# A four-layer model on one core: where GpSimd's clears and a spread run, how wide the rate products are, where the last bias is added

**Profiler page.** One profiled execution on the slowest core, in us unless ns is written; L12 is line 12 of the kernel. 1 busy time (PEld: TensorE's weight loads), 2 busy tenths in 40 slices (PEclk: granted clock), 3 DMA queues, 4 the chain that ended last, 5 costly groups with the idle time before them and its releaser, 6 DMA issues. The chain is left out here.

```text
span 3016.2 us, 43117 instructions
## 1 busy us (share of the span) xinstructions
PE 2854.5 (95%) x15612; PEld 1776.5 (59%) x15612; DVE 2171.2 (72%) x4488; ACT 1481.5 (49%) x2925; POOL 744.3 (25%) x614
## 2 busy tenths in 40 slices
PE   6999999999976999999999999999999978889798
PEld 3666666666644555555555555555555445456587
DVE  7888888888835877777777778777777366666655
ACT  3666666666651344444444444444444432444443
POOL 1000000000000244444344444444444410056200
PEclk7999999999997899999999999999999988855599
DMA  4121212121005011111011111011110010000000
GB/s 101 28 50 31 51 30 53 28 53 23 1 11 127 1 42 43 43 28 36 22 43 42 43 31 41 15 42 43 43 43 1 1 41 8 8 1 2 18 1 15
DMA packets 45619, 96.57 MB, mean 32 GB/s; under 512 B 13456, under 2 KB 33632, under 8 KB 37216
## 3 DMA queue, kind: packets, MB, share of 16 engines
q1 hardware_dynamic: 45408, 93.83, 13.7%
HBM read 35.87 MB, written 7.34 MB: 14 GB/s over the span
## 5 line engine op out<-in xcount | busy, mean ns | idle before, releaser
L1014 ACT ACTIVATE l1a_PT<-l1a_st 128x512 f32<-128x512 f32 x1024 | 596.6, 598 | 760.8 <-PE l1a_st L930 757.2
L1031 DVE TENSOR_REDUCE l1a_m<-l1a_aux 128x1 f32<-128x512 f32 x1024 | 667.9, 688 | 126.3 <-PE l1a_aux L892 124.4
L981 POOL TENSOR_TENSOR l1a_acc<-l1a_acc,l1a_PT 128x1024 f32<-128x1024 f32 x224 | 569.7, 2543 | 680.3 <-ACT l1a_PT L1014 680.3
L507 DVE TENSOR_REDUCE l0s_mquad<-l0s_mx 128x1 f32<-128x512 f32 x1024 | 635.5, 684 | 140.6 <-PE l0s_mx L387 140.6
L481 ACT ACTIVATE l0s_PT<-l0s_st 128x512 f32<-128x512 f32 x1024 | 528.9, 602 | 272.9 <-PE l0s_st L403 270.4
L943 PE MATMUL l1a_ov<-l1a_PT,l1a_V 128*64 128x512 f32 x2048 | 495.7, 605 | 0.0
L928 PE MATMUL l1a_st<-l1a_QA,l1a_KA 128*128 128x512 f32 x1024 | 447.4, 437 | 2.3 <-issue 2.3
L403 PE MATMUL l0s_st<-l_QS,l_KS 128*128 128x512 f32 x1024 | 437.9, 431 | 5.0 <-ACT l0s_PT L481 2.9
L387 PE MATMUL l0s_mx<-l_KS,l_QS 120*128 120x512 f32 x1024 | 417.0, 415 | 7.1 <-DMA l_QS<-qk_rows 7.0
L930 PE MATMUL l1a_st<-l1a_QB,l1a_KB 65*128 65x512 f32 x1024 | 406.1, 397 | 0.0
L892 PE MATMUL l1a_aux<-l1a_KA,l1a_QA 128*128 128x512 f32 x1024 | 398.5, 436 | 1.3 <-DVE l1a_lo L1043 0.8
(11 more groups left out here) (391 smaller groups left out, 2647.0 us busy)
## 6 DMA issues: line engine op xcount, KB each, us to landing
l1a_KA<-l1a_hi SPq DMA_DIRECT2D x32, 512.0 KB, 8.1
l_KS<-qk_rows SPq DMA_DIRECT2D x64, 192.0 KB
l_QS<-qk_rows SPq DMA_DIRECT2D x128, 96.0 KB
l1a_QA<-l1a_hi SPq DMA_DIRECT2D x16, 512.0 KB, 4.6
l1a_QA<-l1a_lo SPq DMA_DIRECT2D x16, 512.0 KB, 8.9
l1a_QB<-l1a_hi SPq DMA_DIRECT2D x16, 512.0 KB, 4.6
l1a_KB<-l1a_lo SPq DMA_DIRECT2D x16, 512.0 KB, 6.5
qk_rows<-l0s_hi SPq DMA_DIRECT2D x64, 64.0 KB, 5.0
```

The source lines that it names most:

```text
L507: nc.vector.tensor_reduce(mquad[:, u % 2, tile, g:g + 1], mx[:, n % MX0, :], axis=AX.X, op=ALU.max).then_inc(mx_free[n % MX0], 1)
L981: nc.gpsimd.tensor_tensor(acc[:, h % 2, 1, :], first, PT[:, g % PT_SLOTS, :], ALU.add).then_inc(added_pool, 1)
L1014: nc.scalar.activation(PT[:, g % PT_SLOTS, (u % 2) * CW:(u % 2 + 1) * CW], st[:, u % ST1, :], ACT.Exp, scale=1.0 / float(np.sqrt(HD1))).th ...
L1031: nc.vector.tensor_reduce(m4[:, b, q, c:c + 1], src, axis=AX.X, op=ALU.max).then_inc(aux_read, 1)
```

**Old kernel.**

| | us |
|---|---|
| median of 3 runs | 3012.32 |
| lowest and highest | 3011.58, 3017.68 |
| the profiled execution, its own time | 3017.96 |
| the profiled execution, span | 3016.2 |
| TensorE busy | 2854.5 (95%) |
| VectorE busy | 2171.2 (72%) |
| ScalarE busy | 1481.5 (49%) |
| GpSimd busy | 744.3 (25%) |
| mean granted TensorE clock | 0.934 |

**Computes.**

```python
def _L0_attn_ref(x, Wqkv, bqkv, Wo, bo):          # 16 heads of 8
    qkv = x @ Wqkv.T + bqkv                        # reshape(B, H, S, 3 * hd), split in q, k, v
    attn = jax.nn.softmax(jnp.einsum('bhsd,bhtd->bhst', q, k) * (1.0 / math.sqrt(hd)), axis=-1)
    return jnp.einsum('bhst,bhtd->bhsd', attn, v).reshape(B, S, D) @ Wo.T + bo

def _forward(hidden, ...):                         # layer 3 attention, chunks of 64 tokens
    k = _causal_dwconv(hidden @ Wk.T, ckw, ckb)    # v and q likewise, 4 taps
    alpha = (jax.nn.sigmoid(hidden @ aW.T + ab) * 0.1).mean(-1)
    eta = (jax.nn.sigmoid(hidden @ eW.T + eb) * 0.9 + 0.05).mean(-1)
    theta = (jax.nn.softplus(hidden @ tW.T + tb) * LR).mean(-1)
    # per chunk: clipped gradients g of the memory loss, then token by token
    #   Sm = eta * Sm - theta * g ;  Wm = (1 - alpha) * Wm + Sm
    ...
    gate = hidden @ gW.T + gb
    return out * gate

def _expert(x, w1, b1, w3, b3, w2, b2):            # layer 3 feed-forward: 8 experts, the best 2 per token, and a shared one
    h = jax.nn.silu((x @ w1 + b1) * (x @ w3 + b3))
    return h @ w2 + b2
```

**Change tried.**

- GpSimd's clears of `V` in the first attention wait for both semaphores of the normalization (`scaled_all`).
- In `l3_prepare` the identity is loaded first and on a semaphore of its own, and GpSimd's spread waits for that alone.
- The 16 rate products (each 32-bit, so two matmul instructions) write 128 equal columns instead of one; only the first of each is kept, as the next product overwrites the others from its own column on.
- In `l3_prepare` TensorE turns the keys before the last output gate, ScalarE does its last two moves, the copy of the chunk ends and the final Tanh before the last convolved block, and VectorE reduces the squared keys after the last key-query product.
- In `l3_ffn` the second weight is loaded last, on a semaphore of its own, for which TensorE waits before the down products; the shared bias is added to `X` in four pieces behind the multiplications of the first four units.

```diff
--- before.py
+++ after.py
@@ -242,6 +242,10 @@
                 pe.wait_ge(self.s["normed"], self.r * (NT - NC) + (TPC - 1) * c + i + 1)
             self.nc.tensor.transpose(tp[:, t // TPC, (t % TPC) * P:(t % TPC + 1) * P], xn[:, t, :],
                                      self.ident[:, :]).then_inc(self.s["transposed"], 1)
+
+    def scaled_all(self, engine):
+        engine.wait_ge(self.s["normed"], (self.r + 1) * (NT - NC))
+        engine.wait_ge(self.s["scaled"], (self.r + 1) * NC)
 
     def ready(self, engine, c):
         engine.wait_ge(self.s["copied"], self.r * NC + c + 1)
@@ -533,6 +537,7 @@
 
         @block.gpsimd
         def _(pool):
+            norm.scaled_all(pool)
             nc.gpsimd.memset(V[:, :, :, :], 0.0).then_inc(v_set, 1)
             pool.wait_ge(v_set, 1)
             nc.gpsimd.memset(V[:, :, :, HD0:HD0 + 1], 1.0).then_inc(v_set, 1)
@@ -1744,16 +1749,17 @@
         b2 = sb("b2", [E8, D])
         sb2 = sb("sb2", [P, D])
         expert_no = sb("expert_no", [P, E8])
-        loaded = W["loads"].stage(7)
+        loaded = W["loads"].stage(6)
+        w2_in = sem("w2_in")
 
         def load(sp):
             sp.dma_start(gw[:, :], W["L3_ffn_gate_w"]).then_inc(loaded.sem, 16)
             sp.dma_start(gb[:, :], row_of(W["L3_ffn_gate_b"]).broadcast_to([P, E8])).then_inc(loaded.sem, 16)
-            sp.dma_start(w2[:, :, :, :], W["L3_ffn_w2"]).then_inc(loaded.sem, 16)
             sp.dma_start(b13[:, :, :], W["L3_ffn_b13"]).then_inc(loaded.sem, 16)
             sp.dma_start(b2[:, :], W["L3_ffn_b2"]).then_inc(loaded.sem, 16)
             sp.dma_start(sb2[:, :], row_of(W["L3_ffn_sb2"]).broadcast_to([P, D])).then_inc(loaded.sem, 16)
             sp.dma_start(expert_no[:, :], row_of(W["expert_no"]).broadcast_to([P, E8])).then_inc(loaded.sem, 16)
+            sp.dma_start(w2[:, :, :, :], W["L3_ffn_w2"]).then_inc(w2_in, 16)
 
         xn = sb("xn", [P, NT, D])
         wh, wl = F["wh"], F["wl"]
@@ -1855,6 +1861,7 @@
                         last.then_inc(lg_full, 1)
                     if g >= 1:
                         pe.wait_ge(h_done, last_unit(g - 1) + 1)
+                        pe.wait_ge(w2_in, 16)
                         for d in downs_of[g - 1]:
                             down(d)
                     if g in TURNED_AT:
@@ -1915,8 +1922,6 @@
                 link = Chain(dve, dve_order)
                 norm.vector(dve, xn)
                 dve.wait_ge(loaded.sem, loaded.all)
-
-                add_bias(nc, X, sb2, shared_bias)
 
                 def wide(t):
                     return t[:, :].unsqueeze(2).broadcast_to([P, NT, E8])
@@ -1976,6 +1981,10 @@
                 for u in range(UNITS):
                     g = units[u][0]
                     multiply(u)
+                    if u < NC:
+                        x = X[:, TPC * u:TPC * (u + 1), :]
+                        nc.vector.tensor_tensor(x, x, sb2[:, :].unsqueeze(1).broadcast_to([P, TPC, D]), ALU.add
+                                                ).then_inc(shared_bias, 1)
                     if 1 <= u <= 5:
                         route(u - 1)
                     if g >= 1 and u == last_unit(g):
@@ -2057,14 +2066,15 @@
     gb = sb("gb", [P, D])
     ng = sb("ng", [P, D])
     ksq = sb("ksq", [CHUNK, NCH, DM])
-    loaded = W["loads"].stage(13)
+    loaded = W["loads"].stage(12)
+    delta_in = sem("delta_in")
 
     def load(sp):
+        sp.dma_start(delta[:, :], W["chunk_delta"]).then_inc(delta_in, 16)
         sp.dma_start(wp[:, :, :], W["L3_attn_proj"]).then_inc(loaded.sem, 16)
         sp.dma_start(cw[:, :], W["L3_attn_taps"]).then_inc(loaded.sem, 16)
         sp.dma_start(tap_rows[:, :, :].rearrange("p j r -> p (j r)"),
                      row_of(W["L3_attn_tap_rows"]).broadcast_to([P, TAPS * R3])).then_inc(loaded.sem, 16)
-        sp.dma_start(delta[:, :], W["chunk_delta"]).then_inc(loaded.sem, 16)
         sp.dma_start(sum_rows[:, :], W["chunk_sum_rows"]).then_inc(loaded.sem, 16)
         sp.dma_start(lead[:, :], W["chunk_lead"]).then_inc(loaded.sem, 16)
         sp.dma_start(gW[:, :], W["L3_attn_gW"]).then_inc(loaded.sem, 16)
@@ -2165,8 +2175,8 @@
                 pe.wait_ge(ln_done, 1)
                 pe.wait_ge(gate_read, 2)
                 for n in range(NT):
-                    last = nc.tensor.matmul(pp[:, 1, n:n + 1], soft[MAIN, n * P:(n + 1) * P], lead[MAIN, 1:2],
-                                            start=True, stop=True)
+                    last = nc.tensor.matmul(pp[:, 1, n:n + P], soft[MAIN, n * P:(n + 1) * P],
+                                            lead[MAIN, 1:2].broadcast_to([CHUNK, P]), start=True, stop=True)
                 last.then_inc(th_full, 1)
 
             project(0)
@@ -2192,8 +2202,8 @@
             key_query(1)
             gate(2)
             key_query(2)
+            turn()
             gate(3)
-            turn()
             key_query(3)
 
         @block.scalar
@@ -2246,17 +2256,17 @@
             move(0)
             convolved(2)
             move(1)
+            move(2)
+            move(3)
+            nc.scalar.activation(T["Eend"][:, :], chunks(T["E"][MAIN, :])[:, :, CHUNK - 1], ACT.Copy)
+            nc.scalar.activation(gate_half[:, :], cw[:, 0:1], ACT.Tanh)
             convolved(3)
-            move(2)
             act.wait_ge(kt_full, 1)
             for e in range(2):
                 turned = pp[e * CHUNK:(e + 1) * CHUNK, 0, :].rearrange("p (n d) -> p n d", d=DM)
                 nc.scalar.activation(ksq[:, :, :].rearrange("p (n e) d -> p n e d", e=2)[:, :, e, :], turned, ACT.Square
                                      ).then_inc(ksq_done, 1)
                 nc.scalar.activation(T["ktok"][:, :, :].rearrange("p (n e) d -> p n e d", e=2)[:, :, e, :], turned, ACT.Copy)
-            move(3)
-            nc.scalar.activation(T["Eend"][:, :], chunks(T["E"][MAIN, :])[:, :, CHUNK - 1], ACT.Copy)
-            nc.scalar.activation(gate_half[:, :], cw[:, 0:1], ACT.Tanh)
 
         @block.gpsimd
         def _(pool):
@@ -2264,7 +2274,7 @@
             nc.gpsimd.memset(chunks(eta[:, :])[:, :, 0], 0.0).then_inc(starts_set, 1)
             nc.gpsimd.memset(chunks(oma[:, :])[:, :, 0], 0.0).then_inc(starts_set, 1)
             nc.gpsimd.memset(T["state"][:, 0, :, 1, :], 0.0).then_inc(state_set, 1)
-            pool.wait_ge(loaded.sem, loaded.all)
+            pool.wait_ge(delta_in, 16)
             nc.gpsimd.tensor_copy(chunks(d1[:, :]), delta[:, :].unsqueeze(1).broadcast_to([P, NCH, CHUNK])).then_inc(d1_set, 1)
             pool.wait_ge(state_set, 1)
 
@@ -2332,9 +2342,9 @@
             gate(2)
             key_query(2)
             gate(3)
+            key_query(3)
             dve.wait_ge(ksq_done, 2)
             nc.vector.tensor_reduce(T["k2"][:, :], ksq[:, :, :], axis=AX.X, op=ALU.add)
-            key_query(3)
 
 
 def l3_scan(nc, ctx, T, ident, ones):
```

**Effect.** New time over old: 0.9961, so close to no change.

| | before | after |
|---|---|---|
| median of 11 runs, us | 3017.68 | 3004.39 |
| lowest and highest, us | 3011.58, 3020.04 | 3002.67, 3007.45 |
| profiled execution: span, us | 3016.2 | 3004.9 |
| mean granted TensorE clock | 0.934 | 0.935 |

The ratio of the times is 0.9961 (95% interval 0.9951 to 0.9970), 9 to 15 us less. (The table ahead of the prediction had the first three runs of before; eight more were taken since.)

What follows compares the result with a forecast made beforehand. Attention stages are bound by TensorE, but the change acts in short waiting chains at stage edges: 5.4 + 1.6 + 1.6 + 2 + 0.9 = 11.5 us, from 3012.3 to about 3001 us, 8 times in 10 between 2996 and 3007.

Steps and rivals of the forecast that it cites:

- Clears: First attention's normalization: without GpSimd's clears in VectorE's way, everything behind comes about 6.4 us earlier; 5.4 after 1 off.
- the collision: First attention: moved clears, running from about 15 to 22.5 us, meet the first subtraction of low parts; 1 us taken off.
- Early spread: Chunked attention's preparation: the spread of the identity cost its normalization 4.81 us instead of 3.16; gain 1.6 us.
- Wide rate products: Chunked attention's preparation: 128 columns mostly keep the clock up for the convolution behind; gain 1.6 of at most 2.2 us.
- New order at the end: End of the preparation: moves, end column and table load precede the last convolution, VectorE's reduction ends it; about 2 us earlier.
- Last stage: TensorE waited 3.63 us for loads held up by the large second weight; GpSimd's low halves ready earlier; gain 0.9 us.
- The rival: Shifted starts drop the clock some 30 us more in an attention's products, costing 15 to 20 us; slower by over 0.2%: 0.04.

**Why the prediction came out right, and which steps of it did not.**

The forecast was 3001 us, 11.5 less than before, in a range of 2996 to 3007; the time was 3004.39, the ratio 0.9961 (0.9951 to 0.9970), which is 9 to 15 us less. The forecast started from the 3012.3 us of three runs, where eleven runs gave 3017.7; this error of 5 us in the base is no part of the mechanism.

The gain has two causes of about equal size. The one is that GpSimd's 6.9 us clear of the value tile no longer holds VectorE's first normalization: with that wait alone the kernel took 0.9981 of the time (0.9972 to 0.9990), about 5.7 us less, the most of any single edit. The other is the shorter preparation of the chunked attention, 50.28 us instead of 57.23 in the profiles: with the rest of the change and the clears at their old place the kernel took 0.9978 (0.9969 to 0.9987), about 6.6 us less. How the second part divides among its edits is read from profiles of single executions; the times of its edits tried alone (0.9995 to 0.9999) do not differ from before.

**Clears, priced at 6.4 us less 1 for a collision.** The mechanism was right. Done twice, the clear held the twelve normalizing operations for 16.1 us instead of 9.6 and the kernel took 4 to 9 us more. The Trainium skill says why, in "SBUF — State Buffer", section "Who interferes with whom": a tensor_scalar operation, as VectorE's scale-and-shift is one, can take the port pair that GpSimd also uses, the pair is held for a whole instruction, and the other engine blocks; the trace agrees, 9.62 us for what takes 3.17 alone.

The step that failed is the collision: the forecast took 1 us off for the moved clears meeting VectorE's first subtraction of low parts. That subtraction started at 21.02 us, inside a clear that ran to 22.20, and took 1.23 us, as it does alone. By the same section of the Trainium skill an operation with two inputs in SBUF contends with a GpSimd instruction that reads SBUF, not with one that only writes, as a clear does. The trace bears out the other half too: before, the last stage's bias additions, beside GpSimd's subtraction, took up to 1770 ns, against 680 alone:

```profile
L81 DVE TENSOR_TENSOR top_X<-top_X,l3f_sb x4: 680/1230/1770, 2844.5 to 2848.5; 128x512 f32<-128x512 f32 x4
```

The term came out at 5.34 us in the profile all the same, near the 5.4 priced, and that is luck: in this execution the projections began at half rate and took 8.08 us instead of 7.03. The change is not behind that, as far as the profiles show: the projections took 7.11 to 8.08 us in the four kernels with waiting clears, and 7.03 to 7.97 in the six with the clears at once. From the stage's first load to the first product of the maxima, those four took 22.3 to 23.9 us, those six 29.2 to 30.1. The means are 23.1 and 29.7: the clears were worth 6.6 us, and I had priced them 1.2 too low.

**Early spread, priced at 1.6 us.** This step had GpSimd's spread of the identity cost the preparation's normalization 1.6 us. In the profiles it came out at that size, as a sum of three parts: the first gate sum's operation came 14.39 us after the stage's first load instead of 15.95. The normalization took 3.16 us instead of 4.81; the four projections behind it took 2.04 instead of 3.30, since before the clock was still at 0.50 until 14.1 us after the first load, and in the changed kernel only until 10.7; and the spread at its new place held a small operation for 0.57 us, in other kernels with the early spread for up to 1.1. The unseen part is that the old spread hit the normalization only where the loads landed in time for it; in two of six profiles with the old form it ran behind. The spread alone measured 0.9997 (0.9987 to 1.0007).

**Wide rate products, priced at 1.6 of at most 2.2 us.** Half of this step failed. It held that one column each lets the clock fall in the convolution behind, and that 128 columns keep it up. Right was that 128 columns cost nothing to speak of: at full clock 3.74 us against 3.63 with one, since weight loads fill 3.6 us of either. Wrong was that the columns alone decide over the clock. With the wide columns alone the clock fell all the same (10.64 us for rate products and convolution, 10.53 before; ratio 0.9999). Where the normalization was not held, one column gave 8.93 us in three profiles and 128 gave 7.34 in four. So it took both: 1.6 us came with the free normalization and 1.6 with the columns, 3.2 in all where I had 1.6. The cap of 2.2 us was too low as well, since it left out the rate products themselves: they took 4.72 us at 0.75 of the full clock before and 3.74 at 1.00 after. The Trainium skill, "TensorE: Matmul & The Clock Gate", section "What's actually happening", has the clock follow how busy the engine was recently; the direction agrees with the columns. How a wait of TensorE of about 1 us, 25 us earlier, comes to matter, the clock rows show in part. Wherever the clock fell in this stretch, in seven of eleven profiles, it did so 38.0 us after the stage's first load, and stayed low for 6.8 us where the normalization was held and for 3.4 where it was not. With the normalization held, the rate products begin 35.6 us after that load, so that only 2.4 us of them lie ahead of that moment; with it free they begin at 33.7 to 34.3 and are all but through by then. That it is this distance that decides is an argument: every kernel with a free normalization also had the earlier products, and no run separates the two.

**New order at the end, priced at 2 us.** The step moved ScalarE's last work and the table load ahead of the last convolution and left the end to VectorE's reduction. Right: 8.89 us instead of 11.08 from the end of the last convolution. Alone it gave 9.70, since the last key-query products, now waited for, ran at the lower clock (1.97 us instead of 1.15).

**Last stage, priced at 0.9 us.** This step failed. I read TensorE's wait for loads at the start of the feed-forward as one for the large second weight, and had GpSimd's first low half end it next. With that weight last and on its own semaphore TensorE still waited 3.33 us for the small loads, and started 0.3 us sooner. The first low half was ready 1.1 us ahead of TensorE's first product before and still 0.8 us ahead of it after, so it never became the wait. The whole stage took 179.3 to 180.1 us in the four profiles with it and 179.5 to 179.8 in the seven without: no gain.

So the sum held because its misses went both ways. In the profile the first stage gave 5.3 us (5.4 priced), the preparation 6.95 (5.2 priced, the difference being mostly the clock), the last stage 0.32 (0.9 priced), together 12.6; the stretches that the change does not touch took 1.3 back, which leaves 11.3. The rival, a clock that falls for 30 us more in an attention, did not come: the mean clock is 0.934 and 0.935.

**What to carry to other kernels.**

Look at what GpSimd does in the first microseconds of each stage: one long clear or copy beside VectorE's scale-and-shift operations cost nearly its whole length here (6.6 us for a clear of 6.9, 1.65 us of normalization for a copy of 1.9), and it can run a few microseconds later for nothing if its reader is far off. A copy moved earlier can hold something else: here it held a small operation for up to 1.1 us. An operation of two SBUF inputs ran at its usual 1.23 us beside a clear, and took up to 1.77 instead of 0.68 beside an instruction of GpSimd that reads.

A wait for several loads is not shortened by taking the largest out of it before one has seen when the others land.

A part of a change that works on the clock should be tried with the rest as well as alone: in the profiles the wide columns gave nothing alone and 1.6 us with the others.

**What the runs showed of the hardware beyond that.**

In the preparation of the chunked attention the granted clock fell around the rate products and the last convolution in seven of eleven profiles, and in all seven at the same moment: 37.9 to 38.0 us after the stage's first load, though the stages began anywhere from 2578 to 2591 us. So the rate products and the last convolution together took the same time to 0.02 us in kernels of one kind (8.93 us three times with one column, 7.34 four times with 128, all with the normalization not held). There the fall goes with what the engine did in the stage and not with chance. Elsewhere it varied between kernels that do the same: the first stage's projections took 7.11 to 8.08 us with the same code, and the last key-query products 1.13 to 1.94 in kernels whose preparation was the same.

A clear that is one instruction let VectorE in only at its end: with two clears of 6.9 us in a row two normalizing operations were finished between them, and the third took until the second clear was over.
